# New places for the side stages in the engines' orders: a fused Mamba, spectral and mixture-of-experts block on one core

## Chip, cores and metric

The kernel runs on one core of one Trainium2 chip. The metric is the device time of one execution in microseconds, lower is better. The profile of the kernel before the change is one execution of its own, taken with the hardware profiler.

## What is computed

For 128 images of 64 x 64 positions with 4 features, the reference makes a sequence of 65 tokens of 64 channels and runs one block over it:

```
h = mean over hidden of (x @ W.T + b)              # 64 tokens of 64 channels
h = concat([cls_tok, h], axis=1)                   # L = 65 tokens
h = h + attn(layernorm(h))
h = h + moe(layernorm(h))

attn(x): h = ln(ln(x)); xm, res = split(h @ w_in)   # 128 channels each
         u = silu(causal_conv4(xm) + conv_b)
         dt, B, C = split(u @ w_xproj)              # 4, 48, 48
         delta = softplus(dt @ w_dt + b_dt)
         xs = cumsum(delta*u*B * e) / (e + 1e-12),  e = exp(reversed cumsum of delta*A)
         x = x + (sum_n xs*C + u*D) * silu(res) @ w_out
         f = relu(ln(x) @ fc1 * bn1_s + bn1_b)
         out = x + irfft(relu of complex mix of rfft(f)) @ fc2 * bn2_s + bn2_b
moe(x):  x + sum over the 2 best of 8 experts of weight * (gelu(x @ w1 + b1) @ w2 + b2)
```

All arithmetic is float32 except the one-hot expert weights, which are split into bfloat16 parts.

## The kernel before

The 128 images go in 8 blocks of 16. One block's selective scan has 48 states for each of 128 channels. Its main work is a loop of 48 **steps**. In step n each engine has fixed instructions:

- TensorE: every third step it pulls the inputs of the next three states into PSUM (`pull`, shown as `ps<-du,pack`), then adds up z of step n-3 (`ps<-m,pack`) and w of step n-2 (`ps<-wz,pack`).
- VectorE: dBu of step n (L1054), and the scan of step n (L1063).
- GpSimd: w of step n (L563, waits for the scan and for TensorE's sum of the w two steps back) and z of step n (L570, waits for ScalarE's m).
- ScalarE: keeps the ends of the scan (L791), a of step n (L807, needed by the scan), m of step n (L816, waits for TensorE's sum of z of step n-3).

In steps 7, 15, 23, 31, 39 and 47 VectorE does the work of GpSimd too (L1068, L1073, L1076), which takes 2.7 us more of VectorE (its three rows are 0.17, 1.23 and 1.23 us).

Everything else is a **side stage**, interleaved with the steps of the scan. While block i is scanned, the stages in EARLY and LATE finish block i-1 and those in PRE prepare block i+1. So the first turn of the loop (block 0) has only PRE, the last has only EARLY and LATE, and the six between have all. Each stage's place is a number in a table. Place 3n is at the start of step n, 3n+1 between the step's two main instructions, 3n+2 at its end. I write it as step.slot (place 28 is 9.1). All engines run in their own order, and only semaphores tie them:

```python
def side_work_at(place, work, i, ip, pre, post):
    for name, turn in TURNS:
        if name in work and turn == place:
            if name in PRE and pre:
                work[name](i + 1, 1 - ip)
            if name not in PRE and post:
                work[name](i - 1, 1 - ip)
```

Instructions of one engine are never reordered by anything else: an instruction that waits holds all that stand behind it on its engine.

The chains of stages that the text speaks of, in the order of their data:

- **Head** (EARLY): `yg` (L962), `tail_U`, `tail_A` (L971), `tail_a` (L774), `tail_ax`, `tail_x`, `tail_z` (GpSimd), `tail_y` (TensorE, `u_last` and `a_last` matmuls), `yg_last` (L982, L985), `proj` (TensorE, `w_out_half` matmuls), `x1`, `hx`. Then come `turn` (TensorE, `tokd` matmuls, PRE) and `h_out` (L641).
- **Preparation** (PRE): `ln0`, `ln2_c`, `ln2_s` (L604, L607), `ln2_v`, `ln2_r` (L615, L617, L627), `ln2_d` (L889), `ln2_a` (L894), `res0`, `res1`, `cv0`, `cv1`, `v0`, `v1`, `v_exp`, `v0_rnd` and `v1_rnd` (L930), on GpSimd `v0_err` to `v1_du` (L372, L377, L381, L385), `dsum` (L956), `d_last` (L743).
- **Late** (LATE): `ln3`, the spectral stages `f`, `dft`, `mix`, `fc2`, then `ln4`, `logits`, `hid`, `route0` to `route5`, `gelu`, `pair_exp` (L778), `comb`, `pick`, `gate` (L941), `acc0_a`, `acc0_b`, `fin0` (L676), and the same for the second half.

Of the kernel before, what the change touches and what calls it, by code (L numbers as in the profile page):

```python
# [56 lines left out]

EARLY = """yg:4 tail_U:3 tail_A:4 tail_dBu:5 tail_a:9 tail_ax:4 tail_x:4 tail_z:4 tail_y:12 yg_last:14 proj:17 x1:19  # L60
    hx:13 hx_b:22""".split()
PRE = """pads:20 turn:19 h_out:22 ln0_c:22 ln0_s:24 ln0_v:22 ln0_r:24 ln0_d:23 ln0_x:21 ln2_c:26 ln2_s:27 ln2_v:29
    ln2_r:28 ln2_d:29 ln2_a:29 res0:29 res0_t:31 res0_g:32 res1:35 res1_t:35 res1_g:34 cv0_a:37 cv0_b:37
    cv0_t:40 cv0_u:38 cv1_a:43 cv1_b:43 cv1_t:44 cv1_u:42 v0:45 v0_abs:46 v1:46 v1_abs:47 v_exp:47 v0_rnd:46
    v0_err:44 v0_log:46 v0_sum:46 v0_du:46 bc0:46 bc0_out:48 v1_rnd:46 v1_err:46 v1_log:46 v1_sum:47
    v1_du:47 bc1:51 bc1_out:51 dsum:51 d_last:58""".split()
LATE = """ln3_c:64 ln3_s:65 ln3_v:64 ln3_r:65 ln3_d:66 f0_a:68 f0_b:70 f0_out:70 dft0:71 dft0_out:72 mix0:72
    mix0_out:73 fc20:75 fc20_out:74 f1_a:77 f1_b:77 f1_out:77 dft1:79 dft1_out:79 mix1:81 mix1_out:82
    fc21:83 fc21_out:83 idft:85 hA:87 ln4_c:86 ln4_s:88 ln4_v:89 ln4_r:88 ln4_d:87 logits:92 logits_out:90
    hid0:92 hid0_out:93 route0:95 hid1:94 hid1_out:94 route1:95 hid2:95 hid2_out:96 route2:95 hid3:98  # L70
    hid3_out:96 route3:95 gelu0:96 pair_exp:96 route4:96 route5:96 comb0:100 comb0_out:102 comb1:100
    comb1_out:102 pick0:101 gate0:100 pick1:101 gate1:104 pick2:105 gate2:105 pick3:107 gate3:107 acc0_a:109
    acc0_b:112 fin0:117 hid4:117 hid4_out:120 hid5:119 hid5_out:121 hid6:123 hid6_out:124 hid7:125
    hid7_out:128 gelu1:131 pick4:129 gate4:130 pick5:132 gate5:132 pick6:133 gate6:132 pick7:134 gate7:133
    acc1_a:139 acc1_b:140 fin1:143 out_turn:143 out_out:143""".split()
# [1452 lines left out]
```

## Time and profile before

| | |
|---|---|
| three runs | 2159.59, 2161.1 and 2163.99 us, median 2161.1 |
| profiled execution, its own time | 2169.6 us |
| profiled execution, span from first to last instruction | 2167.8 us |
| busy of that span: TensorE, VectorE, ScalarE, GpSimd | 68, 78, 64, 77% |
| mean granted TensorE clock | 0.71 of full speed |

A share is an average over the whole span: VectorE and GpSimd are busy at about the same share and each waits for the other at different places. The span holds a start-up of 79 us, eight turns of the loop of 48 steps (first 226 us, six of 253 to 257 us, last 223 us) and an ending of about 115 us in which the last block is finished.

### The profile page before, as it was taken

The numbers are of one execution on the slowest core, as the hardware profiler recorded it, in microseconds if no ns is written. First come the engines' busy times: TensorE is split into PE (matmuls) and PEld (weight loads), VectorE is DVE, ScalarE is ACT, GpSimd is POOL, SyncE is SP. The second block draws the span as 40 slices with busy tenths as digits, with TensorE's granted clock in tenths as the row PEclk, the third lists the DMA queues.
The fourth block names the chain that finished last, engine by engine and source line by source line (L and its number), as shares of the span: only waits on it lengthen the run. The fifth ranks groups of instructions, "written<-read, shape, count | busy, mean of one in ns | idle before, by whom it ended". The sixth has DMA issues, their size and how long they took to land.

```text
span 2167.8 us, 32536 instructions
## 1 busy us (share of the span) xinstructions
PE 1484.7 (68%) x11694; PEld 688.2 (32%) x11694; DVE 1698.7 (78%) x1339; ACT 1394.0 (64%) x1809; POOL 1675.3 (77%) x789
## 2 busy tenths in 40 slices
PE   5375667587767677586675767766865866577775
PEld 3141124242433324242242423423232422133253
DVE  2588997879887887868978897888978789888802
...
GB/s 69 189 65 137 118 99 60 112 85 99 104 63 114 104 105 57 115 89 104 109 51 115 90 99 106 60 117 89 91 83 116 90 100 93 63 77 72 52 1 6
DMA packets 66846, 193.32 MB, mean 89 GB/s; under 512 B 14448, under 2 KB 22640, under 8 KB 66416
## 3 DMA queue, kind: packets, MB, share of 16 engines
q1 hardware_dynamic: 66672, 191.09, 35.2%
...
q14 instruction: 76, 0.62, 0.1%
...
## 4 chain that ended last, share of the span: by engine, by line
PE 29%; DVE 24%; POOL 17%; ACT 14%; issue 13%; DMA 2%; DVEq 0%; POOLq 0%; SPq 0%; ACTq 0%
PE ps L1089 29%; POOL wz L563 9%; DVE xs L1063 9%; DVE ps L1054 6%; POOL m L570 5%; ACT m L816 3%; ACT a L807 2%; DVE ps L1063 2%; DVE ps L1073 1%; ACT L615 1%; DVE m L1076 1%; ACT ln L617 1%; ACT L816 1%; ACT ln L610 1%; DVE room L941 1%
## 5 line engine op out<-in xcount | busy, mean ns | idle before, releaser
L563 POOL TENSOR_TENSOR wz<-xs,Ct 128x1024 f32<-128x1024 f32 x336 | 746.0, 2220 | 258.6 <-DVE xs L1063 190.7
L1063 DVE TENSOR_TENSOR_SCAN xs<-a,ps 128x1024 f32<-128x1024 f32 x336 | 768.0, 2286 | 114.9 <-ACT a L807 62.2
L570 POOL TENSOR_TENSOR m<-m,wz 128x1024 f32<-128x1024 f32 x336 | 792.6, 2359 | 38.5 <-ACT m L816 8.6
L816 ACT ACTIVATE m<-dsum_t,eps_col,Ahalf 128x1024 f32<-128x1024 f32 x384 | 475.0, 1237 | 348.5 <-PE ps L1089 340.8
L1054 DVE TENSOR_TENSOR ps<-ps,Bt 128x1024 f32<-128x1024 f32 x384 | 472.7, 1231 | 80.3 <-PE ps L1089 64.5
L807 ACT ACTIVATE a<-delta_t,Aneg 128x1008 f32<-128x1008 f32 x384 | 431.2, 1123 | 10.4 <-DMA delta_t<-delta_scratch 10.4
L1089 PE MATMUL ps<-m,pack 128*32 128x256 f32 x3072 | 321.6, 510 | 90.7 <-POOL m L570 88.7
L1089 PE MATMUL ps<-wz,pack 128*32 128x256 f32 x2688 | 288.1, 512 | 134.8 <-POOL wz L563 134.6
L1089 PE MATMUL ps<-du,pack 32*128 32x512 f32 x512 | 213.5, 904 | 128.0 <-DVE ps L1054 99.0
L1089 PE MATMUL ps<-room,pack 128*32 128x260 f32 (+5 forms) x1050 | 240.6, 550 | 76.2 <-DVE room L894 36.0
L1089 PEld LDWEIGHTS ps<-m,pack 128*32 128x32 f32 x3072 | 84.1, 129 | 312.6 <-POOL m L570 173.8
L1089 PEld LDWEIGHTS ps<-room,pack 128*32 128x32 f32 (+4 forms) x1050 | 116.1, 209 | 211.3 <-issue 81.8
L1089 PEld LDWEIGHTS ps<-wz,pack 128*32 128x32 f32 x2688 | 77.0, 131 | 305.4 <-POOL wz L563 224.0
L1089 PEld LDWEIGHTS ps<-du,pack 32*128 32x128 f32 x512 | 55.8, 252 | 187.5 <-DVE ps L1054 129.2
L1063 DVE TENSOR_TENSOR_SCAN ps<-a,ps 128x1024 f32<-128x1024 f32 x48 | 110.2, 2296 | 5.2 <-ACT a L807 0.3
L791 ACT ACTIVATE x_end<-xs 128x16 f32<-128x16 f32 x336 | 72.8, 217 | 46.3 <-DVE xs L1063 46.2
L1089 PE MATMUL ps<-pack,room 65*128 65x66 f32 (+2 forms) x624 | 69.7, 266 | 24.4 <-ACT room L682 20.0
L1089 PE MATMUL ps<-room,pick 24*128 24x260 bf16 x128 | 36.6, 392 | 62.9 <-DVE room L941 56.5
L1073 DVE SCALAR_TENSOR_TENSOR ps<-m,ps 128x1024 f32<-128x1024 f32 x48 | 59.0, 1229 | 24.4 <-ACT m L816 22.4
L1089 PEld LDWEIGHTS ps<-pack,room 65*128 65x128 f32 (+2 forms) x624 | 65.1, 188 | 37.4 <-ACT room L682 25.1
L903 DVE TENSOR_TENSOR room<-ln,ps 128x520 f32<-128x520 f32 x16 | 11.1, 696 | 84.0 <-ACT ps L627 84.0
L1089 PE MATMUL ps<-ln,pack 128*128 128x260 f32 x128 | 42.4, 461 | 35.0 <-ACT ln L611 25.1
...
## 6 DMA issues: line engine op xcount, KB each, us to landing
delta_t<-delta_scratch SPq DMA_DIRECT2D x128, 520.0 KB, 4.7
dsum_t<-dsum_scratch SPq DMA_DIRECT2D x128, 520.0 KB, 6.4
...
```

Of the source, the lines that this page charges most:

```text
L563: pool.tensor_tensor(img(wz[:, p, :], GRID), img(xs[:, p, :], GRID), head(Ct[:, ip, n % NG, :]), ALU.mult).then_inc(s["w_done"], 1)
L570: pool.tensor_tensor(m[:, n % 3, :], m[:, n % 3, :], wz[:, p, :], ALU.mult)\
L610: act.activation(two(ln_sq[:, :]), side[:, :, 0:Q], ACT.Square).then_inc(s[which + "_squared"], 1)
L615: act.preload_act_table_set(LOG_EXP)
L617: act.activation(two(ln_r[:, :]), side[:, :, 0:Q], ACT.Ln, bias=eps_col[:, eps:eps + 1])\
L791: act.activation(x_end[:, p, n, :], xs[:, n % 2, GRID - 1::GRID], ACT.Copy, scale=2.0)\
L807: act.activation(a[:, n % 2, :, 1:GRID], img(delta_t[:, g % 2, :])[:, :, 1:GRID], ACT.Exp, scale=Aneg[:, n:n + 1]).then_inc(s["a_ready"], 1)
L816: act.activation(img(m[:, n % 3, :], GRID), head(dsum_t[:, g % 2, :]), ACT.Tanh, scale=Ahalf[:, n:n + 1], bias=eps_col[:, 3:4]).then_inc(s ...
L1054: dve.tensor_tensor(img(flat(psX), GRID), img(flat(psDU), GRID), head(Bt[:, ip, n % NG, :]), ALU.mult)\
L1063: dve.tensor_tensor_scan(to, a[:, p, :, :].rearrange("p e l -> p (e l)"), flat(psX), 0.0, ALU.mult, ALU.add).then_inc(s["x_done"], 1)
L1073: dve.scalar_tensor_tensor(flat(psX), m[:, n % 3, :], 1.0, flat(psX), ALU.add, ALU.mult)\
L1089: return pe.matmul(o, lhsT, rhs, start=start, stop=stop, skip_group_check=True)
```

## The change

Only the table of places changes. No instruction, size, buffer or wait is added or removed, and the lists keep their order, so what runs before the first turn and after the last keeps its order too. Of 120 places most move by one to five; the lines that the prediction speaks of:

```diff
-EARLY = """yg:4 tail_U:3 tail_A:4 tail_dBu:5 tail_a:9 tail_ax:4 tail_x:4 tail_z:4 tail_y:12 yg_last:14 proj:17 x1:19
-    hx:13 hx_b:22""".split()
+EARLY = """yg:1 tail_U:0 tail_A:2 tail_dBu:3 tail_a:4 tail_ax:2 tail_x:2 tail_z:3 tail_y:9 yg_last:11 proj:13 x1:16
+    hx:13 hx_b:20""".split()
...
-    acc0_b:112 fin0:117 hid4:117 hid4_out:120 hid5:119 hid5_out:121 hid6:123 hid6_out:124 hid7:125
+    acc0_b:113 fin0:113 hid4:117 hid4_out:118 hid5:119 hid5_out:121 hid6:120 hid6_out:121 hid7:122
```

Other moves of weight, as step.slot before and after:

| stage | engine | before | after |
|---|---|---|---|
| ln2_s, ln2_r | ScalarE | 9.0, 9.1 | 9.1, 9.2 |
| ln2_v, ln2_d, ln2_a | TensorE, VectorE | 9.2 | 10.0 |
| res0, res1 | TensorE | 9.2, 11.2 | 11.0, 12.0 |
| cv0_t and v_exp | ScalarE | 13.1, 15.2 | 13.1, 16.0 |
| v1_log, v1_sum, v1_du | GpSimd | 15.1, 15.2, 15.2 | 16.0 |
| d_last | ScalarE | 19.1 | 21.0 |
| ln4_d | VectorE | 29.0 | 30.0 |
| pair_exp | ScalarE | 32.0 | 32.1 |
| gate0, gate2, gate3 | VectorE | 33.1, 35.0, 35.2 | 34.0, 35.2, 36.0 |
| pick2, pick3 | TensorE | 35.0, 35.2 | 35.1, 36.1 |
| fin0 | ScalarE | 39.0 | 37.2 |

Three places in the orders. The first is TensorE in steps 3 to 6 of a middle block; `yg,w_out_half` and the `x,pack` behind it are `proj`, `u_last` and `a_last` are `tail_y`, `tokd` is `turn`. Before:

```order
L1089 MATMUL ps<-du,pack 128x512 x2
L1089 MATMUL ps<-m,pack 32x256 x4
L1414 REGISTER_ALU
L1089 MATMUL ps<-wz,pack 32x256 x4
L1089 MATMUL ps<-u_last,diagD 32x4 x16
L1089 MATMUL ps<-a_last,pack 32x12 x64
L1089 MATMUL ps<-m,pack 32x256 x4
L1414 REGISTER_ALU
L1089 MATMUL ps<-wz,pack 32x256 x4
L1089 MATMUL ps<-m,pack 32x256 x4
L1414 REGISTER_ALU
L1089 MATMUL ps<-wz,pack 32x256 x4
```

Behind them stand `proj` and the pull of step 6. After the change the same stretch reads:

```order
L1089 MATMUL ps<-du,pack 128x512 x2
L1089 MATMUL ps<-u_last,diagD 32x4 x16
L1089 MATMUL ps<-a_last,pack 32x12 x64
L1089 MATMUL ps<-m,pack 32x256 x4
L1414 REGISTER_ALU
L1089 MATMUL ps<-wz,pack 32x256 x4
L1089 MATMUL ps<-m,pack 32x256 x4
L1089 MATMUL ps<-yg,w_out_half 64x260 x16
L1089 MATMUL ps<-x,pack 128x260 x2
L1414 REGISTER_ALU
L1089 MATMUL ps<-wz,pack 32x256 x4
L1089 MATMUL ps<-m,pack 32x256 x4
```

`tail_y` moved ahead of one z and one w, and `proj` ahead of two w and one z that it stood behind.

The second is ScalarE in steps 8 to 10. The first `L816` is m of step 8, `L604` and `L607` are `ln2_s`, `L615` to `L627` are `ln2_r`. Before:

```order
L816 ACT_TABLE_LOAD
L816 ACTIVATE m<-dsum_t,eps_col,Ahalf 128x1024
L602 REGISTER_ALU
L604 ACTIVATE ln<-ps,center_b 128x520
L607 ACTIVATE ln<-ps,center_b 128x520
L288 REGISTER_ALU
L807 ACTIVATE a<-delta_t,Aneg 128x16x63
L615 ACT_TABLE_LOAD
L617 ACTIVATE ln<-ps,eps_col 128x520
L626 REGISTER_ALU
L627 ACTIVATE ps<-ln 128x2x260
```

The same place after the change:

```order
L816 ACTIVATE m<-dsum_t,eps_col,Ahalf 128x1024
L288 REGISTER_ALU
L807 ACTIVATE a<-delta_t,Aneg 128x16x63
L602 REGISTER_ALU
L604 ACTIVATE ln<-ps,center_b 128x520
L607 ACTIVATE ln<-ps,center_b 128x520
L288 REGISTER_ALU
L816 ACTIVATE m<-dsum_t,eps_col,Ahalf 128x1024
L615 ACT_TABLE_LOAD
L617 ACTIVATE ln<-ps,eps_col 128x520
L626 REGISTER_ALU
L627 ACTIVATE ps<-ln 128x2x260
```

The a of step 9 now stands ahead of `ln2_s`, and the m of step 9 ahead of `ln2_r`.

The third is GpSimd at step 16, `L563` being w and `L570` z of that step. Before:

```order
L372 TENSOR_TENSOR room<-room 128x520
L377 TENSOR_TENSOR room<-room 128x520
L381 TENSOR_TENSOR room<-room 128x520
L385 TENSOR_TENSOR room<-room,u 128x520
L560 REGISTER_ALU
L563 TENSOR_TENSOR wz<-xs,Ct 128x1024
L569 REGISTER_ALU
L570 TENSOR_TENSOR m<-m,wz 128x1024
```

The same place after the change:

```order
L372 TENSOR_TENSOR room<-room 128x520
L560 REGISTER_ALU
L563 TENSOR_TENSOR wz<-xs,Ct 128x1024
L377 TENSOR_TENSOR room<-room 128x520
L381 TENSOR_TENSOR room<-room 128x520
L385 TENSOR_TENSOR room<-room,u 128x520
L569 REGISTER_ALU
L570 TENSOR_TENSOR m<-m,wz 128x1024
```

The w of step 16 moved ahead of the last three instructions of the softplus.

## Rows read from the trace of the kernel before

**Rows 1.** The page, part 1: busy time and share of the span.

```profile
PE 1484.7 (68%) x11694; PEld 688.2 (32%) x11694; DVE 1698.7 (78%) x1339; ACT 1394.0 (64%) x1809; POOL 1675.3 (77%) x789
```

**Rows 2.** The page, part 5: count, busy, mean, idle before, releaser.

```profile
L570 POOL TENSOR_TENSOR m<-m,wz 128x1024 f32<-128x1024 f32 x336 | 792.6, 2359 | 38.5 <-ACT m L816 8.6
L563 POOL TENSOR_TENSOR wz<-xs,Ct 128x1024 f32<-128x1024 f32 x336 | 746.0, 2220 | 258.6 <-DVE xs L1063 190.7
```

**Rows 3.** Busy time of each engine in a middle turn and in the first.

```profile
305.00:558.30 253.30, 184.54 (x1485) 87.40 (x1485) 211.11 (x164) 175.09 (x227) 211.71 (x98) 0.73 0.37 93
79.00:305.00 226.00, 136.16 (x908) 43.96 (x896) 194.69 (x127) 141.31 (x182) 201.12 (x93) 0.61 0.48 117
```

**Rows 4.** Timeline of TensorE, block 2: start, length, operands, count.

```profile
574.35 1.88 PE L1089 MATMUL ps<-a_last,pack 128*32 128x12 f32 x128
583.94 3.70 PE L1089 MATMUL ps<-yg,w_out_half 32*64 32x260 f32 x32
590.27 7.73 PE L1089 MATMUL ps<-tokd,room 128*128 128x128 f32 x32
```

**Rows 5.** Timelines of VectorE, GpSimd and ScalarE, head of block 2, idle in brackets.

```profile
580.70 2.17 POOL L563 TENSOR_TENSOR wz<-xs,Ct 128x1024 f32<-128x1024 f32 x1
580.92 2.00 DVE L985 TENSOR_TENSOR yg<-y_last,gate 128x16 f32<-128x16 f32 x1
589.82 1.23 DVE L1054 TENSOR_TENSOR ps<-ps,Bt 128x1024 f32<-128x1024 f32 x1 [3.37 <-PE ps L1089]
598.04 0.69 ACT L641 ACTIVATE H<-ps,tokw 128x512 f32<-128x512 f32 x1 [4.63 <-PE ps L1089]
600.50 1.23 DVE L1073 SCALAR_TENSOR_TENSOR ps<-m,ps 128x1024 f32<-128x1024 f32 x1 [3.19 <-ACT m L816]
```

**Rows 6.** TensorE alone in two stretches: busy (count), granted clock, DMA.

```profile
583.90:588.60 4.70, 4.70 (x40) 0.62 0.82 204
756.80:762.00 5.20, 5.20 (x24) 0.50 0.96 236
```

**Rows 7.** Timeline of ScalarE, steps 9 and 10 of block 2.

```profile
609.84 1.13 ACT L807 ACTIVATE a<-delta_t,Aneg 128x1008 f32<-128x1008 f32 x1
613.01 0.61 ACT L627 ACTIVATE ps<-ln 128x520 f32<-128x520 f32 x1
```

**Rows 8.** Timelines of VectorE and GpSimd around L894, twice.

```profile
41.04 0.49 DVE L894 TENSOR_SCALAR room<-ln,pack 128x520 f32<-128x520 f32 x1
613.58 2.17 POOL L563 TENSOR_TENSOR wz<-xs,Ct 128x1024 f32<-128x1024 f32 x1
614.54 1.49 DVE L894 TENSOR_SCALAR room<-ln,pack 128x520 f32<-128x520 f32 x1
```

**Rows 9.** Timelines of VectorE and GpSimd, softplus of block 3.

```profile
643.19 0.77 DVE L930 TENSOR_SCALAR room<-room 128x520 f32<-128x520 f32 x2 [3.26 <-ACT room L732]
653.36 3.45 DVE L956 TENSOR_TENSOR_SCAN room<-room,not_last 128x1040 f32<-128x1040 f32 x1 [1.87 <-POOL room L381]
654.59 4.18 POOL L563 TENSOR_TENSOR wz<-xs,Ct 128x1024 f32<-128x1024 f32 x1
661.16 2.17 POOL L563 TENSOR_TENSOR wz<-xs,Ct 128x1024 f32<-128x1024 f32 x1
```

**Rows 10.** Timelines of ScalarE and GpSimd, routing.

```profile
736.07 0.22 ACT L778 ACTIVATE room<-room 65x16 f32<-65x16 f32 x1 [0.72 <-DVE room L1020]
742.76 2.17 POOL L563 TENSOR_TENSOR wz<-xs,Ct 128x1024 f32<-128x1024 f32 x1 [11.61 <-DVE xs L1063]
```

**Rows 11.** Timelines of TensorE, ScalarE and VectorE, steps 36 to 38.

```profile
756.84 5.10 PE L1089 MATMUL ps<-room,pack 128*128 128x260 f32 x16
763.74 1.68 PE L1089 MATMUL ps<-room,pack 128*64 128x260 f32 x8
765.14 1.12 ACT L807 ACTIVATE a<-delta_t,Aneg 128x1008 f32<-128x1008 f32 x1
766.30 2.29 DVE L1063 TENSOR_TENSOR_SCAN xs<-a,ps 128x1024 f32<-128x1024 f32 x1 [1.81 <-ACT a L807]
```

More of the change, by code:

```diff
@@ L55 @@
 ONCE = DST - len(BOTH)
-EARLY = """yg:4 tail_U:3 tail_A:4 tail_dBu:5 tail_a:9 tail_ax:4 tail_x:4 tail_z:4 tail_y:12 yg_last:14 proj:17 x1:19
-    hx:13 hx_b:22""".split()
[L62 to L72, printed above, removed]
-    acc0_b:112 fin0:117 hid4:117 hid4_out:120 hid5:119 hid5_out:121 hid6:123 hid6_out:124 hid7:125
-    hid7_out:128 gelu1:131 pick4:129 gate4:130 pick5:132 gate5:132 pick6:133 gate6:132 pick7:134 gate7:133
-    acc1_a:139 acc1_b:140 fin1:143 out_turn:143 out_out:143""".split()
+EARLY = """yg:1 tail_U:0 tail_A:2 tail_dBu:3 tail_a:4 tail_ax:2 tail_x:2 tail_z:3 tail_y:9 yg_last:11 proj:13 x1:16
+    hx:13 hx_b:20""".split()
@@ new lines @@
+PRE = """pads:20 turn:19 h_out:22 ln0_c:22 ln0_s:24 ln0_v:22 ln0_r:24 ln0_d:24 ln0_x:21 ln2_c:26 ln2_s:28 ln2_v:30
+    ln2_r:29 ln2_d:30 ln2_a:30 res0:33 res0_t:32 res0_g:33 res1:36 res1_t:35 res1_g:36 cv0_a:38 cv0_b:39
+    cv0_t:40 cv0_u:39 cv1_a:43 cv1_b:43 cv1_t:43 cv1_u:42 v0:45 v0_abs:46 v1:48 v1_abs:47 v_exp:48 v0_rnd:46
+    v0_err:45 v0_log:45 v0_sum:45 v0_du:45 bc0:48 bc0_out:48 v1_rnd:46 v1_err:45 v1_log:48 v1_sum:48
+    v1_du:48 bc1:52 bc1_out:50 dsum:51 d_last:63""".split()
+LATE = """ln3_c:63 ln3_s:64 ln3_v:66 ln3_r:66 ln3_d:66 f0_a:68 f0_b:68 f0_out:70 dft0:72 dft0_out:73 mix0:75
+    mix0_out:76 fc20:78 fc20_out:77 f1_a:78 f1_b:78 f1_out:77 dft1:80 dft1_out:81 mix1:82 mix1_out:84
+    fc21:84 fc21_out:85 idft:85 hA:88 ln4_c:88 ln4_s:89 ln4_v:89 ln4_r:89 ln4_d:90 logits:92 logits_out:91
+    hid0:93 hid0_out:94 route0:96 hid1:94 hid1_out:95 route1:96 hid2:94 hid2_out:95 route2:96 hid3:96
+    hid3_out:95 route3:96 gelu0:95 pair_exp:97 route4:96 route5:96 comb0:100 comb0_out:99 comb1:100
+    comb1_out:102 pick0:100 gate0:102 pick1:100 gate1:104 pick2:106 gate2:107 pick3:109 gate3:108 acc0_a:110
+    acc0_b:113 fin0:113 hid4:117 hid4_out:118 hid5:119 hid5_out:121 hid6:120 hid6_out:121 hid7:122
+    hid7_out:123 gelu1:129 pick4:126 gate4:129 pick5:132 gate5:130 pick6:134 gate6:133 pick7:135 gate7:135
+    acc1_a:139 acc1_b:142 fin1:143 out_turn:143 out_out:143""".split()
```

## The prediction

> **What bounds the kernel now.** The page's busy shares come first [rows 1]: VectorE and GpSimd are both near 78%, so no engine is the bound by itself. The groups of instructions say what they wait for [rows 2]: GpSimd's w is idle ahead of it for 258.6 us, 190.7 of them put down to VectorE's scan. Next the turns [rows 3]: in the 253.3 us of a middle turn VectorE is busy 211.1 and GpSimd 211.7, so each idles some 42 us; ScalarE (175) has more slack. The two run in lockstep, z of one step behind w, w behind the scan, and a time is lost only where the chain of one of them breaks. The last two views, timelines with the waits in brackets, show where that happens in a middle turn: at the head, where TensorE is in `proj` and `turn` [rows 4 to 6]; in preparation at `ln2_a` and at the softplus [rows 7 to 9]; in routing at step 32 [rows 10]; and at steps 37 and 38, at the end of the first half of the output [rows 11]. The other steps run at GpSimd's w plus z, 2.2 + 2.4 = 4.6 us [rows 2], and no place changes that. So the sum asks at each of these five places whether the chain comes earlier or later. The offsets below are "after minus before", in the times of blocks 2 and 3.
>
> **The head: a gain.** Now z4 and w4 (I number instructions by step) go ahead of `proj`, which waits for yg_last's `yg` (L985, 580.92 to 582.92) and then for TensorE itself: it starts at 583.94 and is slow, 3.70 + 1.14 us [rows 4] at a mean clock of 0.62 [rows 6]. The pull of step 6 stands behind it, hence VectorE's 3.37 us for dBu6 [rows 5], and `turn` at 590.27 takes 7.73. Everything of steps 6 and 7 behind `turn` waits for its end: v7 at 600.50 is 3.19 us late. After the change `tail_y` stands one z and one w earlier. Its matmuls start at 573.90 today because GpSimd's tail stages end there, so the matmuls end at 576.23, as now. L985 moves to 11, behind scan3. It reads SBUF twice and ends when GpSimd's op that it overlaps ends: today w3, 580.70 to 582.87, against 582.92 [rows 5]. One step earlier that op is w2, which ends at 578.31, so `yg` is ready at about 578.4 instead of 582.92. `proj` then stands behind z0, w1 and z1 adds of TensorE (0.64 to 1.08 each) and can start at about 578.9, 5.0 earlier. Behind it are now w2, z2 and w3 adds (3 x 1.08) which were ahead of it. GpSimd cannot be that much earlier: its z3 follows w3 without a gap and ends near 585.3. `turn` starts between 586 and 587.4 instead of 590.27, and v7 gains 2.9 to 4.3 us. I take **-3.4**, nearer the cautious end because the z and w adds behind `proj` reach GpSimd late. ScalarE's m3 waits through `proj` too, but a4's result was early by more than that, so it costs nothing.
>
> **Preparation: a loss.** `ln2_r` moves behind a9 (1.13) [rows 7] and m9 (1.24). Its exp ended at 613.62; with 2.37 more work ahead and 0.97 less wait for the scan it ends at 615.1: +1.4. L894 then meets another instruction of GpSimd. Alone it takes 0.49 us; where w runs (613.58, 2.17) it took 1.49 and ended 0.28 behind it [rows 8]. I take that as: one of the two waits for the other. After the change it falls into z9, which ends at 617.8, so it ends at 618.1 against 616.03: +0.7 beyond the +1.4. The Trainium skill, "SBUF — State Buffer", section "Who interferes with whom", says that a VectorE instruction in a two-port mode and a GpSimd instruction that reads SBUF hold the shared pair for their whole length, whoever issues first, so the other fully blocks. The row agrees (1.49 against 0.49). By that rule the +0.7 stands; without it this place would cost +1.4 alone. `res1`, `cv0`, `cv1` and `v0` then stand behind one more pull or gate, which adds +0.65, so the softplus's L930 [rows 9] comes +2.75 later. What it feeds: three GpSimd instructions, `dsum` on VectorE (653.36, which took 3.45, and w16, started 1.23 later, took 4.18 instead of 2.17). With w16 now ahead of `v1_log` and `v1_sum`, `dsum` starts 2.2 us later again, at about 658.4, and it blocks z16 in place of w16. By walking w16, z16 and w17 through this, w17 stands at 664.3 where it was 661.16 [rows 9]: a **local loss of 3.1** us. The bounds of this term are 1.4 (only the LN chain is later, everything else finds slack) and 4.5 (`dsum` and z16 in full behind one another). After it the turn stands at -0.3.
>
> **Late stages: first back, then lost.** In steps 18 to 24 the places move by one to three, ScalarE and TensorE have slack, and GpSimd's gaps there take up part of the preparation's 3.1: I find a net of -1.25 at w24 (bounds -2 and +0.5). The largest gap of the turn, 11.61 us ahead of w32 [rows 10], ends with scan32, which stands behind the routing's VectorE work and so behind L778's exp (736.07). Routing belongs to block i-1 and hangs on the head, not on the preparation: what arrives there is the head's -3.4, less about 0.4 because `pair_exp` now has a32 (1.12) ahead of it while `ln4_d` one place later frees scan29. So scan32 comes at **-3.0** net. From there gate0, pick2 and pick3, which go to 34.0, 35.1 and 36.1, lose 1.1 more before the next matmul of the output. In the times of before, with the head's -3.4 set aside, that puts `acc0_a` at 756.84 + 0.4 + 1.1 = 758.3 [rows 11].
>
> The last place is the clearest one. `fin0` (L676), which waits for `acc0_b`, was in step 39; it now stands at the end of step 37 on ScalarE, ahead of a38. Today a38 (765.14) ends at 766.26 and the scan of step 38 has waited 1.81 for it [rows 11]. `acc0_a` took 5.10 us at a clock of 0.50 [rows 6], and `acc0_b` 1.68, ending at 765.42. With `acc0_a` at 758.3 the sum is 758.3 + 5.10 + 0.9 of adds + 1.7 to 2.6 of `acc0_b` = 766.0 to 766.9; I take 766.5. `fin0` 0.37 and its latency, then x_end 0.21 and a38 1.12, end at 768.3. So scan38 starts at 768.4 against 766.30: +2.1 in place. With the head that is -3.4 + 2.1 = **-1.3** for the whole turn where w40 begins. Steps 40 to 47 are VectorE's (scan, dBu, gates without a gap) and hand the offset on.
>
> **Sum.** Six middle turns at -1.3 are -7.8. The first turn has only preparation: +3.1. The last has head and late stages without preparation: here the head's gain is worth more, about -2.5. Start-up and ending keep their order: 0. In all -7.2 us. The profiled execution took 2169.6, so it would take 2162.4; the median of the three runs is 8.5 lower, and the same difference gives **2154** us (-0.33%). I call 0.2% (4.3 us) what a measurement of this kernel can tell from no change.
>
> The bounds per middle turn: head -2.9 to -4.3; of preparation's 1.4 to 4.5 between nothing and all comes through at w24; late 0 to +3. Not all bad ends fall together, so I use -4.5 to +2, which is -27 to +12 us.
>
> **Rivals.**
> 1. *The forecast*, net -0.5 to -2.5 per turn: 2147 to 2161. Chance 0.4.
> 2. *The preparation costs only 1.4.* For it: VectorE had 1.87 us of wait ahead of `dsum` [rows 9], and GpSimd's slack may take up what I charge to `dsum`. Against it: [rows 8, 9] show both collisions. Net -3 per turn, -18 in six, +1.4 in the first, -2.5 in the last: 2142. Chance 0.2.
> 3. *Stall for stall.* Each gain only makes the next wait longer, because a later stage (`pick`, `acc0_b`) is set by TensorE's slow clock and not by the head. For it: the 11.61 us of w32 [rows 10], which swallow what comes early before them, and the 5.10 at half clock [rows 11]. Then the total is +-3 us: 2161. Chance 0.15.
> 4. *`fin0` turns it over* (the other side). ScalarE stands still in `fin0` until `acc0_b` is done, and a38, the scan, dBu and w all stand behind it. If `acc0_a` starts later than I say, or `acc0_b` too runs at 0.50, 2.6 instead of 1.68 us, the acc is ready later still. The point that decides is scan38 at 766.3 + 3.4 = 769.7, that is an acc ready at 767.8: from there the head's gain is gone. At +1.8 per middle turn, +3 in the first and -1 in the last: 2174, rounded down to 2172 because VectorE-bound steps absorb some. Chance 0.2.
> 5. *The change does what it says*, all its places together worth more: head -4.3 and nothing lost behind it: 2136. Chance 0.05.
>
> **Range.** From rival 5 and the lower bound per turn to rival 4 it goes 2132 to 2173. Faster by over 0.2% is rival 2, 5 and three quarters of 1: 0.55. Within 0.2%: the rest of 1 and most of 3: 0.20. Slower: rival 4 and a rest of 3: 0.25.
>
> **What the profile of after would show.** Right: `proj` some 5 us earlier in its turn, v7 waiting less than 1 us; L894 beside z and not w, ending at z's end; L930 2.5 us later in its turn; `dsum` behind w16 and z16 long (over 4 us) in place of w16; fin0's wait on ScalarE and a scan38 that waits over 3 us. Wrong: a first turn that is not longer than 226 us (then preparation is free), a middle turn above 254 us (then `fin0` or `pick` bind), or w32's wait gone or longer. What would make it wrong most easily is the step at 37: it rests on TensorE's low clock there.

## The result and the profile after

| | before | after |
|---|---|---|
| median of four runs | 2160.4 us | 2110.7 us |
| ratio, 95% interval | | 0.9766 (0.9749 to 0.9782) |
| span of the profiled execution | 2167.8 us | 2110.3 us |
| mean granted TensorE clock | 0.71 | 0.74 |

The change saved 50 us, 2.3%. The forecast was 2154 with a range down to 2132: the sign was right and the size was wrong by a factor of seven. The two profiled spans differ by 57.5 us, because the profiled execution of before (2169.6 us) was 9 us above its median and that of after (2112.1) only 1: what the profiles show by part is some 8 us more in all than what the medians show. The busy shares of after, page part 1, answer to [rows 1]:

```profile
PE 1414.9 (67%) x11694; PEld 666.6 (32%) x11694; DVE 1700.2 (81%) x1339; ACT 1392.2 (66%) x1809; POOL 1673.5 (79%) x789
```

VectorE and GpSimd do the same work in less time; TensorE is busy 70 us less with the same 11694 matmuls, so more of them ran at the higher clock. The groups of part 5 answer to [rows 2] (count, busy, mean, idle before, releaser):

```profile
L563 POOL TENSOR_TENSOR wz<-xs,Ct 128x1024 f32<-128x1024 f32 x336 | 731.6, 2177 | 229.4 <-DVE xs L1063 204.0
L570 POOL TENSOR_TENSOR m<-m,wz 128x1024 f32<-128x1024 f32 x336 | 807.6, 2404 | 34.7 <-ACT m L816 4.5
```

w is no longer stretched by `dsum` (2220 to 2177 ns), z is (2359 to 2404). The turns, to be set against [rows 3] (columns as there; the middle turn of block 1 and the first turn):

```profile
303.30:549.30 246.00, 173.71 (x1463) 82.28 (x1463) 211.62 (x165) 173.87 (x226) 210.87 (x98) 0.76 0.38 94
79.10:303.30 224.20, 136.83 (x904) 46.34 (x896) 193.95 (x127) 139.74 (x179) 201.05 (x93) 0.61 0.47 118
```

The six middle turns take 241 to 247 us, where they took 253 to 257. To see where, I cut each turn at the starts of its scans and took the mean over the six middle turns (us):

| steps | what lies there | before | after | difference |
|---|---|---|---|---|
| 0 to 8 | head | 48.3 | 44.2 | -4.1 |
| 8 to 16 | LN, convolution | 41.0 | 41.7 | +0.6 |
| 16 to 20 | softplus, `dsum` | 20.2 | 21.8 | +1.6 |
| 20 to 24 | `d_last`, ln3 | 22.2 | 20.4 | -1.8 |
| 24 to 29 | spectral stages | 29.3 | 19.6 | -9.6 |
| 29 to 32 | ln4, routing | 20.9 | 26.5 | +5.6 |
| 32 to 40 | pick, gate, first half out | 35.7 | 35.6 | -0.1 |
| 40 to 48 | second half out | 36.5 | 35.2 | -1.2 |

Outside these turns the first turn is 1.6 us shorter, the last 4.4 us shorter, the start-up as before, and the ending, from the last scan on, 2.7 us longer (115.6 to 118.3).

The head first. The timeline of TensorE in block 2, for [rows 4], which starts at 549.3 now and at 558.3 before:

```profile
570.24 2.31 PE L1089 MATMUL ps<-yg,w_out_half 32*64 32x260 f32 x32
576.80 7.73 PE L1089 MATMUL ps<-tokd,room 128*128 128x128 f32 x32
```

The timelines of VectorE and ScalarE there, for [rows 5]:

```profile
568.00 1.18 DVE L985 TENSOR_TENSOR yg<-y_last,gate 128x16 f32<-128x16 f32 x1
577.11 1.23 DVE L1054 TENSOR_TENSOR ps<-ps,Bt 128x1024 f32<-128x1024 f32 x1
584.57 0.69 ACT L641 ACTIVATE H<-ps,tokw 128x512 f32<-128x512 f32 x1 [3.08 <-PE ps L1089]
587.03 1.23 DVE L1073 SCALAR_TENSOR_TENSOR ps<-m,ps 128x1024 f32<-128x1024 f32 x1 [2.36 <-ACT m L816]
```

`proj` starts 20.9 us into the turn where it started at 25.6, dBu6 waits for nothing, and v7 comes 4.4 us earlier in this turn (3.7 in the mean of six). It still waits 2.36 us, where the forecast had less than 1. L985 ended 19.9 into the turn; the forecast had 20.1 (578.4). `proj` itself took 2.31 us for 3.70 in [rows 4], at a mean granted clock of 0.85 for 0.52.

In preparation, L894 and the z9 beside it (timelines of GpSimd and VectorE), for [rows 8], and `dsum` with z16 and w17, for [rows 9]:

```profile
601.97 2.34 POOL L570 TENSOR_TENSOR m<-m,wz 128x1024 f32<-128x1024 f32 x1
602.20 2.41 DVE L894 TENSOR_SCALAR room<-ln,pack 128x520 f32<-128x520 f32 x1
...
641.82 3.45 DVE L956 TENSOR_TENSOR_SCAN room<-room,not_last 128x1040 f32<-128x1040 f32 x1 [3.84 <-POOL room L381]
643.04 4.36 POOL L570 TENSOR_TENSOR m<-m,wz 128x1024 f32<-128x1024 f32 x1
647.53 2.18 POOL L563 TENSOR_TENSOR wz<-xs,Ct 128x1024 f32<-128x1024 f32 x1
```

Both collisions came as forecast. L894 began 0.23 us behind the start of z9 and ended 0.30 us behind its end, at 2.41 instead of 0.49 us: it is held until z9 is done. The Trainium skill, "SBUF — State Buffer", section "Who interferes with whom", says that of a VectorE instruction in a two-port mode and one of GpSimd, whichever issues first gets the shared pair for the whole instruction; the trace agrees. `dsum` now stretches z16 (4.36), not w16.

The other signs that the forecast named: L930 was to come 2.5 us later in its turn and started 3.9 earlier in the mean (1.5 earlier in the first turn). The first turn took 224.2 us, not more than 226, so by the forecast's own sign the preparation is free. w32 waited longer, 13.5 to 14.5 us for 11.6 to 11.7, which the forecast had named as a sign of being wrong. scan38 waited 2.7 to 2.8 us in three middle turns and 0.1 in the other three, not over 3 (before: 1.5 to 1.8 in five, 0.1 in one).

### The profile page after: what moved, and what is told of

Its sections match the earlier page's. It is cut to its first block, busy times and chain, and to the rows that moved or that the text cites. A ratio compares the mean times of both kernels' runs of the same rounds, so it can differ in the third digit from the quotient of the medians.

```text
span 2110.3 us, 32543 instructions
## 1 busy us (share of the span) xinstructions
PE 1414.9 (67%) x11694; PEld 666.6 (32%) x11694; DVE 1700.2 (81%) x1339; ACT 1392.2 (66%) x1809; POOL 1673.5 (79%) x789
## 4 chain that ended last, share of the span: by engine, by line
PE 29%; DVE 23%; POOL 18%; ACT 14%; issue 14%; DMA 1%; DVEq 0%; POOLq 0%; SPq 0%; ACTq 0%
PE ps L1089 29%; DVE xs L1063 11%; POOL wz L563 9%; POOL m L570 6%; DVE ps L1054 5%; ACT m L816 3%; ACT a L807 2%; ACT L615 1%; DVE ps L1063 1%; ACT ln L617 1%; POOL room L381 1%; POOL room L377 1%; POOL a_last L544 1%; POOL room L372 1%; DVE room L894 1%
## 5 line engine op out<-in xcount | busy, mean ns | idle before, releaser
L563 POOL TENSOR_TENSOR wz<-xs,Ct 128x1024 f32<-128x1024 f32 x336 | 731.6, 2177 | 229.4 <-DVE xs L1063 204.0
L570 POOL TENSOR_TENSOR m<-m,wz 128x1024 f32<-128x1024 f32 x336 | 807.6, 2404 | 34.7 <-ACT m L816 4.5
L816 ACT ACTIVATE m<-dsum_t,eps_col,Ahalf 128x1024 f32<-128x1024 f32 x384 | 474.6, 1236 | 294.5 <-PE ps L1089 287.2
L1089 PE MATMUL ps<-m,pack 128*32 128x256 f32 x3072 | 315.2, 500 | 122.8 <-POOL m L570 113.2
L1089 PE MATMUL ps<-wz,pack 128*32 128x256 f32 x2688 | 283.0, 503 | 76.7 <-POOL wz L563 76.7
L1089 PE MATMUL ps<-du,pack 32*128 32x512 f32 x512 | 193.7, 841 | 143.3 <-DVE ps L1054 115.1
L1089 PE MATMUL ps<-room,pack 128*32 128x260 f32 (+5 forms) x1050 | 226.1, 525 | 74.9 <-DVE room L894 30.0
L1089 PEld LDWEIGHTS ps<-room,pack 128*32 128x32 f32 (+4 forms) x1050 | 108.1, 197 | 195.6 <-issue 58.7
L1089 PEld LDWEIGHTS ps<-du,pack 32*128 32x128 f32 x512 | 49.3, 235 | 211.9 <-DVE ps L1054 162.4
L1073 DVE SCALAR_TENSOR_TENSOR ps<-m,ps 128x1024 f32<-128x1024 f32 x48 | 59.0, 1229 | 19.8 <-ACT m L816 17.4
L1089 PE MATMUL ps<-pack,room 65*128 65x66 f32 (+2 forms) x624 | 64.9, 255 | 14.0 <-DVE room L903 8.7
L1089 PE MATMUL ps<-room,pick 24*128 24x260 bf16 x128 | 35.6, 382 | 56.0 <-DVE room L941 36.5
L1089 PE MATMUL ps<-ln,pack 128*128 128x260 f32 x128 | 46.5, 496 | 37.3 <-ACT ln L611 19.6
L751 ACT ACTIVATE room<-ps,pack 128x520 f32<-128x520 f32 x64 | 43.9, 690 | 41.5 <-PE ps L1089 41.5
```

Of the source, the lines that this page charges most:

```text
L563: pool.tensor_tensor(img(wz[:, p, :], GRID), img(xs[:, p, :], GRID), head(Ct[:, ip, n % NG, :]), ALU.mult).then_inc(s["w_done"], 1)
L570: pool.tensor_tensor(m[:, n % 3, :], m[:, n % 3, :], wz[:, p, :], ALU.mult)\
L751: act.activation(two(hid[:, r % 4, :]), pair(r + 1, final(b))[:, :, 0:Q], ACT.Identity, bias=w("b1")[:, r % 4:r % 4 + 1]).then_inc(s["hid_ ...
L816: act.activation(img(m[:, n % 3, :], GRID), head(dsum_t[:, g % 2, :]), ACT.Tanh, scale=Ahalf[:, n:n + 1], bias=eps_col[:, 3:4]).then_inc(s ...
L1073: dve.scalar_tensor_tensor(flat(psX), m[:, n % 3, :], 1.0, flat(psX), ALU.add, ALU.mult)\
L1089: return pe.matmul(o, lhsT, rhs, start=start, stop=stop, skip_group_check=True)
```

## The experiments

Each kernel ran against the kernel before on the same chip; ratios with 95% intervals are against that. Where I compare parts of a turn, they come from one profiled execution of each kernel, as the mean of its six middle turns. The diffs here show only entries cut out of the lines of the table.

**One part of the table alone.** The first three put in the new places of EARLY, of PRE, or of LATE, and leave the rest as before. In each the edit is one of the three strings of the table. That of EARLY is shown whole ahead of the prediction; of the other two a few entries:

```diff
-PRE:  ln2_s:27 ln2_v:29 ln2_r:28 res0:29 v1_log:46 v1_sum:47 d_last:58
+PRE:  ln2_s:28 ln2_v:30 ln2_r:29 res0:33 v1_log:48 v1_sum:48 d_last:63
...
-LATE: mix0:72 mix0_out:73 ln4_d:87 pair_exp:96 gate0:100 fin0:117
+LATE: mix0:75 mix0_out:76 ln4_d:90 pair_exp:97 gate0:102 fin0:113
```

> The kernel before with only the 13 places of EARLY changed. Theory A (three separate gains that add up: the head, the spectral stages, a little in preparation): the head comes 3.6 to 4.8 us earlier in each of seven turns and nothing behind it takes it back, so -20 to -30 us, 2130 to 2140. Rival B (the places only work together: an early head runs into the old waits of ScalarE in steps 24 to 28 and is swallowed there): 2150 to 2160. The forecast on record had -3.4 per turn for this part, so 2137.

Measured: 2141.3 us, ratio 0.991 (0.9886 to 0.9934), -20 us. Steps 0 to 8 took 44.5 instead of 48.3, every other part as before. The head's gain is there without the other places, and rival B is out.

> The kernel before with only the 29 places of PRE changed. The forecast on record had +3.1 us per turn here, in seven turns 2182 if nothing swallows it. Theory A now, from the first turn of the changed kernel's profile (which has PRE alone and was 1.6 us shorter): +2 us at the softplus, given back at steps 20 to 22, in all -1 to -1.6 per turn, 2149 to 2154. Rival B: no difference, 2160.

Measured: 2162.5 us, ratio 1.0002 (0.9979 to 1.0025). Steps 16 to 20 took 21.8 (+1.6), 20 to 24 took 21.8 (-0.4; in the first turn 17.7 for 19.5, which cancels the +1.8 there). L894 ended 1.7 us later in its turn, for 2.1 forecast, but L930, to which this was to pass on, was not later. No cost can be told: 22 us of loss by the forecast's term are not there, though up to 5 us would fit the interval. At step 24 the middle turns of the profile were 1.1 us later than before; their steps 24 to 32, with the old places, then took 47.9 for 50.1, by the clock as it turned out below, and this execution (2155.5 us) was 7 us below the median of its kernel.

> The kernel before with only the 63 places of LATE changed. Theory A: ScalarE no longer stands still in the evictions of the spectral stages, -5 to -10 us per turn in steps 24 to 28, about 5 given back in steps 29 and 31; seven turns: -10 to -30 us, 2130 to 2150. Rival C (the clock: the stretch of steps 24 to 28 was at 0.77 to 0.84 before and 1.00 after because all before it is at other times, not because of the late places): no more than -5, 2155 to 2160. The forecast on record had +2.1 per turn for this part, so 2175.

Measured: 2131.5 us, ratio 0.9856 (0.9832 to 0.988), -30 us. Steps 24 to 29 took 19.7 instead of 29.3, 29 to 32 took 27.1 instead of 20.9, 20 to 24 took 21.4 instead of 22.2, and 40 to 48 took 35.3 instead of 36.5 (e1 36.5, e2 36.6). The three parts add up: -20, 0 and -30 make the -50. The step that the forecast priced at -1.75 and +1.7 is the one that brings 30 us.

**Which of the late places.** The first eviction of the spectral stages seemed the cause. Timelines of ScalarE and VectorE before, block 2, steps 24 and 25:

```profile
692.60 0.48 ACT L692 ACTIVATE room<-ps,pack 128x264 f32<-128x264 f32 x1 [4.08 <-PE ps L1089]
...
696.71 2.29 DVE L1063 TENSOR_TENSOR_SCAN xs<-a,ps 128x1024 f32<-128x1024 f32 x1 [2.96 <-ACT a L807]
```

And after:

```profile
677.78 0.49 ACT L692 ACTIVATE room<-ps,pack 128x264 f32<-128x264 f32 x1 [1.60 <-PE ps L1089]
...
680.27 2.29 DVE L1063 TENSOR_TENSOR_SCAN xs<-a,ps 128x1024 f32<-128x1024 f32 x1
```

ScalarE stood 4.08 us in L692 with a25 behind it. So I moved the evictions alone:

```diff
-mix0_out:73 fc20_out:74 mix1_out:82 fc21_out:83
+mix0_out:76 fc20_out:77 mix1_out:84 fc21_out:85
```

> The kernel before with four numbers changed: the evictions mix0_out, fc20_out, mix1_out and fc21_out on ScalarE three, three, two and two places later, TensorE as before. Theory A in its strict form (head-of-line wait of ScalarE is all of it): the 4.08 us wait of L692 and the 2.96 us of scan25 go, and -4 to -8 us per turn, 2110 to 2135. Rival D (the transforms are late anyway, so later evictions only move the wait to the next matmul of TensorE): 2155 to 2165. Rival C (clock) too: 2155 to 2160.

Measured: 2225.0 us, ratio 1.0294 (1.0269 to 1.0319): 63 us slower. All my theories missed it. Steps 24 to 29 took 36.8 us. The timeline of TensorE, ScalarE and VectorE in block 2 of this kernel:

```profile
702.80 2.08 PE L1089 MATMUL ps<-fc2s,room 128*66 128x64 f32 x16 [2.70 <-ACT room L692]
...
705.96 1.24 ACT L816 ACTIVATE m<-dsum_t,eps_col,Ahalf 128x1024 f32<-128x1024 f32 x1 [3.21 <-PE ps L1089]
...
712.94 2.29 DVE L1063 TENSOR_TENSOR_SCAN xs<-a,ps 128x1024 f32<-128x1024 f32 x1 [7.34 <-ACT a L807]
```

TensorE's `fc20` stayed at 25.0 and now stood waiting for an eviction that ScalarE does at 25.1, with the sums of z and w behind it; ScalarE's m waited for those sums. Here a stage and the stage it feeds have to move together: the wait of one engine, with all its later work behind it, was only handed to the next.

Next both engines' places, 12 of the 19 spectral ones:

```diff
-mix0:72 mix0_out:73 fc20:75 fc20_out:74 f1_a:77 f1_b:77
-dft1:79 dft1_out:79 mix1:81 mix1_out:82 fc21:83 fc21_out:83
+mix0:75 mix0_out:76 fc20:78 fc20_out:77 f1_a:78 f1_b:78
+dft1:80 dft1_out:81 mix1:82 mix1_out:84 fc21:84 fc21_out:85
```

> The kernel before with 12 places of the spectral stages changed, evictions of ScalarE and matmuls of TensorE together: mix0, mix0_out, fc20, fc20_out, f1_a, f1_b, dft1, dft1_out, mix1, mix1_out, fc21, fc21_out. Theory A (ScalarE stood in L692 with a25 and m behind it, and the pair must move together): steps 24 to 29 of a middle turn take 19 to 21 us instead of 25.4 to 30.8, routing keeps its 20.9 us; seven turns by -5 to -10, so 2090 to 2125, more than all the late places together gave. Rival E (what is won there is needed again at steps 29 to 32, where the ln4 chain of matmuls waits for the same hx): 2130 to 2150. Rival C (clock): 2155 to 2160.

Measured: 2156.5 us, ratio 0.9971 (0.9956 to 0.9986), -6 us: less than any theory but C. Steps 24 to 32 took 48.0 us for 50.1. Their step 28 took 9.1 to 9.9 us in the middle turns (before 8.1, after 3.7). The rest of the late places is needed as well. From the other side, all 19 spectral places (the 12 above and those of ln3, f0_b and dft0) put back in the kernel after:

```diff
-ln3_c:63 ln3_s:64 ln3_v:66 ln3_r:66 f0_b:68 dft0:72 dft0_out:73 mix0:75 ...
+ln3_c:64 ln3_s:65 ln3_v:64 ln3_r:65 f0_b:70 dft0:71 dft0_out:72 mix0:72 ...
```

> The kernel after with the 19 changed places of the spectral stages put back. Theory A: the whole gain of the late places and more is lost, because steps 24 to 29 go back to 25 to 31 us: 2150 to 2180. Rival E: the loss is only 30 us, 2140. Rival B (the gain sits in many places together): 2120 to 2130.

Measured: 2140.0 us, ratio 0.9882 (0.9857 to 0.9907), so most of the 30 us are lost, as rival E said. Steps 24 to 32 took 49.8 us in the mean, but in one turn 45.4. And the 19 places from hA to pair_exp put back in the kernel after:

```diff
-hA:88 ln4_c:88 ln4_s:89 ln4_r:89 ln4_d:90 ... route0:96 ... hid3:96 ... gelu0:95 pair_exp:97
+hA:87 ln4_c:86 ln4_s:88 ln4_r:88 ln4_d:87 ... route0:95 ... hid3:98 ... gelu0:96 pair_exp:96
```

> The kernel after with the 19 changed places from hA to pair_exp (the fourth layer norm and routing) put back. Theory A2 (two parts that need each other): steps 24 to 29 take 27 us as in e5, steps 29 to 32 take 20.9, together 48 against 46.1 after: +2 per turn in seven turns, 2124. If this part is worth nothing by itself (e6 with it and without the spectral part was at 49.8 against 50.1 before): 2111.

Measured: 2116.0 us, ratio 0.9807 (0.9772 to 0.9842). Steps 24 to 29 took 25.5, 29 to 32 took 20.9: together 46.3 against 46.1. These places only shift 5 to 6 us of waiting from 24 to 29 into 29 to 32. The -9.6 and the +5.6 of the table above are for the most part one wait that has moved, and only their sum, -4, has to be explained.

**The clock.** The one turn of e6 that stood out led to the granted clock. The stretches of steps 24 to 29 before, turns of block 1 and block 4 (windows: length, busy and count of TensorE, weight loads, VectorE, ScalarE, GpSimd, granted clock, DMA share, GB/s):

```profile
436.62:466.55 29.93, 28.24 (x220) 16.21 (x218) 18.21 (x11) 20.69 (x29) 22.68 (x10) 0.82 0.29 73
1200.62:1226.06 25.44, 23.75 (x220) 14.52 (x218) 18.21 (x12) 20.57 (x29) 21.58 (x10) 0.98 0.40 92
```

The same kernel, the same 220 matmuls, 4.5 us apart. After, blocks 1 and 2:

```profile
431.56:451.95 20.39, 18.67 (x168) 11.96 (x166) 17.60 (x10) 14.43 (x22) 17.55 (x8) 0.93 0.51 119
676.61:695.48 18.87, 17.15 (x167) 11.20 (x165) 17.60 (x11) 14.22 (x21) 16.19 (x8) 1.00 0.54 129
```

I took steps 24 to 32 (where the shifted wait drops out) of each of the seven turns that have late stages, by the mean granted clock of steps 24 to 29. The clock itself stands at 0.50 or at 1.00 (1.2 or 2.4 GHz) at any moment:

| places | clock 0.76 to 0.84 | clock 0.87 to 1.00 | turns at the low one |
|---|---|---|---|
| before | 50.2 to 51.7 us | 45.4, 46.2 | 5 of 7 |
| new EARLY only (e1) | 50.0 to 51.7 | 44.7, 47.2 | 5 of 7 |
| new PRE only (e2) | 50.7, 51.6 | 45.5 to 46.7 | 2 of 7 |
| after, spectral places old (e6) | 49.5 to 52.3 | 45.4 | 6 of 7 |
| after | none | 45.6 to 46.8 | 0 of 7 |
| after again (e13) | 47.9, 48.0 | 45.2 to 47.2 | 2 of 7 |
| new LATE only (e3) | 47.9 | 46.5 to 46.8 | 1 of 7 |
| after, fin0 back (e12) | 46.8 to 47.8 | 45.6 to 47.8 | 3 of 7 |
| new spectral, 12 places (e5) | none | 47.4 to 48.7 | 0 of 7 |
| after, ln4 and routing old (e9) | none | 45.1 to 46.8, once 49.0 | 0 of 7 |

Between 24 and 32 the full set of old places is as fast as the full set of new ones as long as the clock stays up. In five of the seven turns of the kernel before it fell to 0.50 in steps 26 and 27, for 6.8 us in three and 10.2 us in two, and then the stretch took 4 to 6 us more. With the new places, where such a fall came, it cost 1 to 2 us. That it came less often rests on one execution of each kernel: the kernel after itself had none in one and two in another (e13), and e2, with the old late places, had two. The mixed set of e5 had no such fall and was still 1 to 3 us slower than before at the high clock.

The order of events in before, block 2 against block 4, shows where a fall costs. The first row is a window of 6.8 us, the others are timelines of TensorE, VectorE and ScalarE:

```profile
700.10:706.90 6.80, 6.80 (x25) 3.85 (x24) 4.93 (x4) 2.88 (x4) 6.64 (x4) 0.50 0.31 86
702.20 2.08 PE L1089 MATMUL ps<-du,pack 32*128 32x512 f32 x4
704.32 1.23 DVE L1054 TENSOR_TENSOR ps<-ps,Bt 128x1024 f32<-128x1024 f32 x1 [1.66 <-PE ps L1089]
707.63 0.86 ACT L692 ACTIVATE room<-ps,pack 128x264 f32<-128x264 f32 x2 [3.46 <-PE ps L1089]
711.52 2.29 DVE L1063 TENSOR_TENSOR_SCAN xs<-a,ps 128x1024 f32<-128x1024 f32 x1 [2.31 <-ACT a L807]
```

And block 4, where the clock stayed up:

```profile
1206.60:1213.40 6.80, 5.63 (x46) 3.95 (x43) 6.56 (x4) 5.79 (x8) 6.34 (x4) 1.00 0.00 1
1210.91 1.13 PE L1089 MATMUL ps<-du,pack 32*128 32x512 f32 x4
1214.10 0.86 ACT L692 ACTIVATE room<-ps,pack 128x264 f32<-128x264 f32 x2 [0.77 <-PE ps L1089]
1217.98 2.29 DVE L1063 TENSOR_TENSOR_SCAN xs<-a,ps 128x1024 f32<-128x1024 f32 x1 [0.69 <-ACT a L807]
```

Up to the scan of step 26 the two turns are 0.8 us apart. Then, in the fall, the pull takes 2.08 for 1.13 and dBu27 waits 1.66 for it, and ScalarE stands 3.46 instead of 0.77 in the second pair of evictions (`mix1_out`), with a28 behind it, so that scan28 waits 2.31 instead of 0.69. These two waits make 3.3 of the 4.0 us between the turns, and both come behind the start of the fall. In e13, block 2, with the new places and a fall of the same length, only one of them is left: L692 waits 2.55 and scan28 1.43, and no dBu waits.

The ending is one more measure of what the clock costs. Its order is the same in every kernel, and it took from 111.2 us at a mean clock of 0.71 (e2, e4) to 118.4 at 0.63 to 0.64 (after, e3, e10, e11).

Two more kernels put one half of the spectral places back, beside the kernel after itself on the same chip:

```diff
-dft0:72 dft0_out:73 mix0:75 mix0_out:76 fc20:78 fc20_out:77 f1_a:78 f1_b:78
+dft0:71 dft0_out:72 mix0:72 mix0_out:73 fc20:75 fc20_out:74 f1_a:77 f1_b:77
```

> The kernel after, unchanged, beside the other three of this group on one chip: 0.9766 of before within its interval, 2105 to 2115. Its turns show how much steps 24 to 32 spread when nothing is changed (46.1 us in the mean, 45.4 to 46.8).

> The kernel after with the first half of the spectral stages put back (dft0, dft0_out, mix0, mix0_out, fc20, fc20_out, f1_a, f1_b). Theory D (a stretch at the lower clock costs 4 to 5 us in the old places and nothing in the new, and it is the second half, at steps 26 to 28, that the stretch falls into): no more than +1 per turn, 2108 to 2117. Theory A (ScalarE's 4.08 us in the first L692): 24 to 26 take 2 to 3 us more in every turn, 2125 to 2135.

> The kernel after with the second half put back (dft1, dft1_out, mix1, mix1_out, fc21, fc21_out). Theory D: where TensorE's clock is low in steps 26 to 28, 24 to 32 take 49 to 50 us, else 46: 2115 to 2135 by the share of such turns. Theory A: 2108 to 2115.

The diff of e15 is of the same kind:

```diff
-dft1:80 dft1_out:81 mix1:82 mix1_out:84 fc21:84 fc21_out:85
+dft1:79 dft1_out:79 mix1:81 mix1_out:82 fc21:83 fc21_out:83
```

Measured: e13 2116.0 (0.9783, 0.9759 to 0.9806), e14 2125.0 (0.9828, 0.9803 to 0.9852), e15 2130.3 (0.9857, 0.983 to 0.9884). The stretches of e14, steps 24 to 29, blocks 2 and 3:

```profile
672.30:695.47 23.17, 22.07 (x171) 13.22 (x173) 17.59 (x10) 15.92 (x22) 18.11 (x8) 0.78 0.47 107
926.46:947.24 20.78, 19.68 (x185) 12.64 (x184) 17.60 (x10) 16.45 (x24) 16.66 (x8) 0.95 0.47 116
```

In e14 steps 24 to 32 took 50.0 us in each of three turns at a clock of 0.78, and 45.8 to 46.9 at 0.92 to 0.95; in e15 49.7 to 51.3 in five turns at 0.78 to 0.81, 46.4 at 0.84 and 47.9 at 0.90. So either half, left at its old place, brings back the turns of 50 us. Theory D's step that only the second half matters was wrong (e14 stood 9 us above e13, though the intervals overlap), and theory A's constant cost in every turn was wrong too.

**The places that the forecast charged.** `v1_log`, `v1_sum` and `v1_du` back ahead of w16:

```diff
-v1_log:48 v1_sum:48 v1_du:48
+v1_log:46 v1_sum:47 v1_du:47
```

> The kernel after with v1_log, v1_sum and v1_du back ahead of w16. dsum comes some 2.2 us earlier and meets w16, not z16. By the forecast's step steps 16 to 20 go from 21.8 back to 20.2 us in eight turns, -1.6 each but the last: -11, 2100. If VectorE's idle time in steps 20 to 24 only grows by as much: 2111.

Measured: 2109.8 us, 0.978 (0.9745 to 0.9815), no difference from after that can be told. Steps 16 to 20 went back to 20.1, 20 to 24 took 0.9 more and 24 to 32 1.1 more.

```diff
-d_last:63
+d_last:58
```

> The kernel after with d_last at 19.1 instead of 21.0. Theory: it is this move that gave back the preparation's loss (steps 20 to 24: 22.2 before, 20.4 after; eight copies on ScalarE of 0.23 us stood ahead of m18): +1.8 per turn, 2123. Rival: these steps are shorter for the ln3 places: 2111.

Measured: 2109.7 us, 0.9771 (0.9736 to 0.9805); steps 20 to 24 stayed at 20.4. The theory is out: `d_last` gave nothing back.

```diff
-fin0:113
+fin0:117
```

> The kernel after with fin0 back at 39.0. The forecast said its place at 37.2 costs 2.1 us per turn: 2097. What the profile after shows: steps 36 to 40 take 17.4 us in three middle turns and 20.1 in three, 19.1 before. If fin0 is what makes the 20.1, it goes to 17.4 to 19.1: 2103 to 2108. If it is acc0_a at the lower clock: 2111.

Measured: 2113.7 us, 0.9798 (0.9764 to 0.9832), no difference that can be told. The traces do show the mechanism. In after, TensorE's `acc0_a` and scan38 of block 1, then `acc0_a` of block 2:

```profile
495.46 5.10 PE L1089 MATMUL ps<-room,pack 128*128 128x260 f32 x16
...
505.20 2.29 DVE L1063 TENSOR_TENSOR_SCAN xs<-a,ps 128x1024 f32<-128x1024 f32 x1 [2.83 <-ACT a L807]
...
738.91 2.76 PE L1089 MATMUL ps<-room,pack 128*128 128x260 f32 x16 [0.78 <-DVE room L941]
```

And a turn of e12 with the slow `acc0_a`:

```profile
1473.20 5.10 PE L1089 MATMUL ps<-room,pack 128*128 128x260 f32 x16
...
1481.79 2.29 DVE L1063 TENSOR_TENSOR_SCAN xs<-a,ps 128x1024 f32<-128x1024 f32 x1 [1.68 <-ACT a L807]
```

With `acc0_a` at the low clock `fin0` adds 2.83 - 1.68 = 1.15 us to the wait of scan38. In the three middle turns of after in which `acc0_a` takes 2.76, scan38 waits 0.1 us, and so it does in the four of e12 that do not have the slow one.

**Towards a faster version.** VectorE's L1025 waits for `pair_exp`, which stands behind a32 (timeline of VectorE after, block 2; before, L1025 was idle 5.0 us in the whole execution, now 25.4):

```profile
719.00 0.17 DVE L1025 TENSOR_SCALAR room<-room 65x16 f32<-65x16 f32 x1 [3.20 <-ACT room L778]
```

> The kernel after with pair_exp back in front of a32. VectorE waited 3.2 us for it, for the table load of gelu to exp, a32 and the exp itself. Theory A: a32 leaves that chain, -1.1 us per turn in seven turns, 2103. Rival F (the scan waits for a32 next and it is the same): 2110.

> The kernel after with pair_exp in front of a32 and gelu0 one step's end later, behind m32. Then the exp of the routing needs no table load and stands behind nothing: VectorE's wait of 3.2 us goes, -3 us per turn in seven turns, 2090. Rival G (gelu0 later makes comb0 and pick0 wait, and the gate chain loses it again): 2105 to 2115.

```diff
-gelu0:95 pair_exp:97
+gelu0:98 pair_exp:96
```

is the edit of e8; e7 has only `pair_exp:96`, with gelu0 left. Measured: e7 2107.1 (0.9748, 0.9729 to 0.9766), e8 2111.3 (0.9767, 0.9748 to 0.9787). In e7 the wait fell to 1.4 us and steps 29 to 32 from 26.5 to 25.7. In e8 it fell to 0.35 and those steps to 24.3, but 32 to 36 rose from 16.8 to 18.8: rival G. Neither is clear of the kernel after (0.9749 to 0.9782). Then e7 and e10 together:

> The kernel after with pair_exp ahead of a32 (e7) and v1_log, v1_sum and v1_du ahead of w16 (e10). By e7 -0.8 us per turn in steps 29 to 32, by e10 -1.7 in steps 16 to 20 of which +0.9 come back in 20 to 24: 2098 to 2107. If it only moves the wait: 2110.

Measured: 2105.5 us, 0.9753 (0.9732 to 0.9775), against 2116.0 of the kernel after in the same group. It is the fastest in that group, but its interval overlaps that of e13 (0.9759 to 0.9806), so that it beats the kernel after is likely and not shown.

## Why the prediction was wrong

Its own steps, per middle turn:

- **The head, -3.4 forecast.** Right in cause and near in size: -4.1 for steps 0 to 8 in the profile and v7 3.7 us earlier in the mean, e1 -20 us in all. The moment of `yg` was met to 0.2 us and the place of the gain too. Two parts were not as said: `proj` ran at a higher clock (2.31 for 3.70), and v7 still waits 2.36 us.
- **Preparation, +3.1 in each turn and in the first.** The collisions came as forecast, the loss did not; this is the first step that failed. Up to L894 the walk holds: in e2, which has the old head, it ended 1.7 us later, for +2.1. The step from there to the softplus fails: L930 was to come 2.75 later, and came 0.6 earlier in the middle turns of e2 and 1.5 earlier in the first turn of after. So `dsum` started only 1.9 later in e2 and 0.45 in the first turn of after, for 5.0. Last, "w17 stands at 664.3" walked w16, z16 and w17 through `dsum`, where GpSimd has the same work to do whatever its order: from w14 to w17 it took 22.5 us before and 22.3 after in the first turn. It is the scans of steps 16 to 20 that come 1.6 later, and steps 20 to 24 give back 1.8, of which the new places of PRE bring 0.4 (e2) and those of LATE 0.8 (e3). The forecast had 2.15 left of this term at step 24; measured, steps 8 to 24, +0.4. The first turn, forecast 3.1 longer, was 1.6 shorter.
- **Late, from w24 to scan32, -1.75 (from -1.25 to -3.0).** This is the step that failed by most. Steps 24 to 32 went from 50.1 to 46.1, -4.0, and scan32 came 7.7 us earlier in its turn (181.9 to 174.2), not 3.0. The prediction let what arrives at scan32 hang on the head alone, and put the new places of the spectral stages at nothing, as moves by one to three within slack. It had none of the rows of steps 24 to 29. In the median of six turns steps 24, 26 and 27 took 6.4, 5.3 and 6.1 us before and 3.7 each after; the 8.1 of step 28 also became 3.7, but most of that came back in steps 29 and 31. e3 and e6 show that these places bring the gain. The 4 us are for the most part the turns in which the clock fell, as the table by clock shows for either set of places.
- **Gates and `fin0`, +1.7.** Measured -0.1 for steps 32 to 40. The term was priced with `acc0_a` at 5.10 in every turn. In three of six it was 2.76, and there the steps 36 to 40 took 17.4 us, where five of six turns before took 19. In the others `fin0`'s place costs 1.15 by e12, not 2.1.
- **Steps 40 to 48, 0.** Measured -1.2, by step 43, 5.9 to 4.1 us in the median, with 0.4 lost again on either side of it; hid6 to gelu1 had moved there by two to five places. I had called these steps VectorE's without a row of them. e3 has the whole of it, so it belongs to LATE; no kernel tested these places by themselves.
- **Last turn and ending, -2.5 and 0.** Measured -4.4 and, in the profile, +2.7, in which the order did not change and the clock did.
- **The rivals.** Stall for stall (3) describes parts well (24 to 29 against 29 to 32; 16 to 20 against 20 to 24) but not the sum. `fin0` (4) is real, at about half of its price and in half of the turns. Of the rivals the nearest in time was 5, at 2136, and it too lies 25 us off.

Two things stand behind these misses. Terms were taken from one turn and one level of the clock and summed at that. And a stage without a row in the prediction was counted as nothing. That the sign came out right was partly luck: -7.2 us was the small difference of gains and losses, and it held its sign because the losses did not come.

What stays open is why the clock falls where it does. It was never varied by itself; what is shown is that turns of the same kernel differ by 4 to 6 us with it, and that in block 2 of before the waits came behind the fall. In that turn TensorE stood idle 1.17 us until 698.77, ahead of the fall at 700.1; but in block 4, which kept its clock, it stood the same 1.17 us at the same place. The Trainium skill, "TensorE: Matmul & The Clock Gate", Part 1, section "What's actually happening", says that the low clock is the default and that activity releases it. The same 16 matmuls at 5.10 and 2.76 us agree with there being two levels; no run here shows what ends the high one.
